# Loading the first x of a gated recurrence from a copy without pads

**Profile.** The page is one execution under the profiler, slowest core; times in us unless marked ns, Lnnn a source line. Parts: engine busy times, 40 slices in busy tenths (PEclk is TensorE's granted clock), DMA queues, the critical chain, the costliest instruction groups (busy, mean ns, idle before and its releaser), DMA issues.

```text
span 142.5 us, 1920 instructions; the slowest of 8 cores (141.2 to 142.5 us)
## 1 busy us (share of the span) xinstructions
PE 135.6 (95%) x586; PEld 109.1 (77%) x586; DVE 118.0 (83%) x106; ACT 85.3 (60%) x96; POOL 25.4 (18%) x40
## 2 busy tenths in 40 slices
PE   6998999999999999999999999999999999999960
PEld 2385888888888888888888888888888888888840
DVE  0517956699799699799899879879999999999894
ACT  3218669999999999987969859858711320000000
POOL 7100041006015025022040030020022202242000
PEclk9999999999999999999999999999999999999999
DMA  3999917995999998999518237317008989999923
GB/s 66 232 204 342 318 35 241 262 338 92 164 204 234 165 230 184 184 213 234 151 66 141 100 70 139 148 9 141 7 0 132 166 82 86 160 137 160 188 90 140
DMA packets 7066, 22.29 MB, mean 156 GB/s; under 512 B 1040, under 2 KB 1552, under 8 KB 6288
## 3 DMA queue, kind: packets, MB, share of 16 engines
q0 software_dynamic: 3024, 13.69, 53.7%
q1 hardware_dynamic: 4032, 8.48, 18.3%
HBM read 14.77 MB, written 7.40 MB: 156 GB/s over the span
## 4 chain that ended last, share of the span: by engine, by line
PE 86%; DMA 6%; DVE 2%; issue 2%; SPq 1%; ACT 1%; DVEq 1%; ACTq 0%
PE logits L772 27%; PE logits L770 27%; PE logits L771 27%; PE logits L731 6%; DMA x_tile<-x_rows_dram 6%; DVE retain L589 1%; DVE retain L635 1%; DVEq L59 0%; ACT wg_high L381 0%; ACT x_high L358 0%; DVE x_tile L635 0%; SPq L231 0%; SPq L241 0%; SPq L242 0%; SPq L239 0%
## 5 line engine op out<-in xcount | busy, mean ns | idle before, releaser
L770 PE MATMUL logits<-x_high,wg_high 128*128 128x512 f32 x108 | 42.0, 389 | 0.0
L771 PE MATMUL logits<-x_low,wg_high 128*128 128x512 f32 x108 | 42.0, 389 | 0.0
L772 PE MATMUL logits<-x_high,wg_low 128*128 128x512 f32 x108 | 42.0, 389 | 0.0
L770 PE MATMUL logits<-x_high,wc_high 128*128 128x512 f32 x64 | 24.9, 389 | 0.0
L771 PE MATMUL logits<-x_low,wc_high 128*128 128x512 f32 x64 | 24.9, 389 | 0.0
L772 PE MATMUL logits<-x_high,wc_low 128*128 128x512 f32 x64 | 24.9, 389 | 0.0
L772 PEld LDWEIGHTS logits<-x_high,wg_low 128*128 128x128 f32 x108 | 20.3, 188 | 4.2
L771 PEld LDWEIGHTS logits<-x_low,wg_high 128*128 128x128 f32 x108 | 20.3, 188 | 4.2
L770 PEld LDWEIGHTS logits<-x_high,wg_high 128*128 128x128 f32 x108 | 20.3, 188 | 4.1
L543 DVE TENSOR_TENSOR_SCAN state<-retain,start_at 128x1032 f32<-128x1032 f32 x8 | 18.5, 2307 | 2.9 <-ACT retain L406 2.9
L553 DVE TENSOR_TENSOR_SCAN total<-retain,ones_at 128x516 f32<-128x516 f32 x16 | 19.4, 1215 | 0.0
(11 more groups left out here) (59 smaller groups left out, 161.8 us busy)
## 6 DMA issues: line engine op xcount, KB each, us to landing
state<-x_rows_dram POOLq DMA_DIRECT2D x8, 516.0 KB, 6.6
out_dram<-state SPq DMA_DIRECT2D x6, 516.0 KB, 5.0
x_high<-x_dram POOLq DMA_DIRECT2D x2, 1024.0 KB, 9.1
x_low<-x_dram POOLq DMA_DIRECT2D x2, 1024.0 KB, 10.8
weight<-w_gates_dram SPq DMA_DIRECT2D x7, 256.0 KB, 7.2
out_dram<-state POOLq DMA_DIRECT2D x3, 516.0 KB, 7.0
x_tile<-x_rows_dram SPq DMA_DIRECT2D x4, 258.0 KB, 8.1
state<-x_rows_dram SPq DMA_DIRECT2D x2, 516.0 KB, 7.5
```

Source lines behind the costliest of these rows:

```text
L770: nc.tensor.matmul(bank[:, :], high, xh, start=c == 0, stop=False)
L771: nc.tensor.matmul(bank[:, :], high, xl, start=False, stop=False)
L772: done = nc.tensor.matmul(bank[:, :], low, xh, start=False, stop=c == KC - 1)
```

**Timings so far.**

| what | before |
|---|---|
| median of 3 runs | 146.07 us (146.03 to 147.21) |
| profiled execution: its own time / span of its slowest core | 144.12 us / 142.5 us |
| spans of the 8 cores | 141.2 to 142.5 us |
| TensorE (PE) busy | 135.6 us, 95% |
| VectorE (DVE) busy | 118.0 us, 83% |
| ScalarE (ACT) busy | 85.3 us, 60% |
| GpSimd (POOL) busy | 25.4 us, 18% |
| share of PE in the chain that ended last | 86%; DMA 6% |

**Computes.**

```python
# x: (128 batch, 128 time, 512 dim), f32; W_*: (512, 512); hidden starts at cond (128, 512)
f = sigmoid(x @ W_f.T + b_f)
i = sigmoid(x @ W_i.T + b_i)
s = f + i + 1e-8
info = (i / s) * (x @ W_h.T + b_h)
log_ret = log(f / s + 1e-8)
log_cum = cumsum(log_ret, time)
scaling = exp(log_cum[last] - shifted(log_cum))
out = x + cumsum(scaling * info, time) + exp(log_cum) * cond
```

**Patch.** The first group's x comes from a new input `x_first`, in which the 128 rows of 512 values of a transfer follow each other in DRAM, and the second group's from `x_second`, with rows of 1024 values. The casts read plain rows. The pads that the second group's load used to bring as zeros into `state[:, 2:4]` are now set by GpSimd, and VectorE waits for that before it writes gated candidates there.

```diff
             for c in range(KC):
-                sp.dma_start(x_tile[:, c, :], x_rows[0, :, c, :]).then_inc(first_x_loaded[c], 16)
+                sp.dma_start(x_tile[:, c, 0:TOK], x_first[c]).then_inc(first_x_loaded[c], 16)
...
         def second_x(i):
-            return flat(state[:, 2 + i, :, :])
+            return flat(state[:, 2 + i, :, :])[:, 0 : 2 * TOK]
...
                 sp.dma_start(
-                    second_x(i), flat(x_rows[1, :, 2 * i : 2 * i + 2, :])
+                    second_x(i), x_second[i]
                 ).then_inc(second_x_loaded[i], 16)
...
                 add_x(k)
+                if k == 0:
+                    pool.wait_ge(x_low_ready, KC + 2)
+                    nc.gpsimd.memset(
+                        state[:, 2:4, :, :].rearrange("p k j (b s) -> p (k j b) s", s=PAD)[:, :, 0:1], 0.0
+                    ).then_inc(pads_ready, 1)
...
-                nc.scalar.copy(steps(x_high[:, 0, c, :]), behind_pads(x_tile[:, c, :])).then_inc(x_high_ready, 1)
+                nc.scalar.copy(steps(x_high[:, 0, c, :]), steps(x_tile[:, c, 0:TOK])).then_inc(x_high_ready, 1)
...
             def info_slot_freed(k):
+                if k < 2:
+                    dve.wait_ge(pads_ready, 1)
...
+        dram("x_first", (KC, P, TOK)),
+        dram("x_second", (2, P, 2 * TOK)),
...
+    first = np.ascontiguousarray(xs[:, 0].reshape(CORES, P, KC, TOK).transpose(0, 2, 1, 3))
+    second = np.ascontiguousarray(xs[:, 1].reshape(CORES, P, 2, 2 * TOK).transpose(0, 2, 1, 3))
```

More of the change, by code:

```diff
@@ L54, with build @@
 assert TIME == P and TOK == 512 and KC == HC == GB == 4 and DIM == HIDDEN
-def build(nc, x, x_rows, w_gates, w_cand, bias_in, cond_in, out, out_last):
+def build(nc, x_first, x_second, x, x_rows, w_gates, w_cand, bias_in, cond_in, out, out_last):
     ctx = ExitStack()
@@ L118, in build @@
         start_ready = sem("start_ready")
+        pads_ready = sem("pads_ready")
         first_x_high = sem("first_x_high")
@@ L367, in split_second @@
                 nc.scalar.copy(
-                    second_half(x_high, 0), behind_pads(second_x(0))
+                    second_half(x_high, 0), steps(second_x(0))
                 ).then_inc(x_high_ready, 1)
@@ L471, in first_high @@
                 nc.vector.tensor_copy(
-                    steps(x_high[:, 0, 0, :]), behind_pads(x_tile[:, 0, :])
+                    steps(x_high[:, 0, 0, :]), steps(x_tile[:, 0, 0:TOK])
                 ).then_inc(first_x_high, 1)
@@ L480, in first_low @@
                 nc.vector.tensor_tensor(
-                    steps(x_low[:, 0, c, :]), behind_pads(x_tile[:, c, :]),
+                    steps(x_low[:, 0, c, :]), steps(x_tile[:, c, 0:TOK]),
                     steps(x_high.bitcast(F32)[:, 0, c, :]), ALU.subtract,
@@ L489, in second_high @@
                 nc.vector.tensor_copy(
-                    second_half(x_high, 1), behind_pads(second_x(1))
+                    second_half(x_high, 1), steps(second_x(1))
                 ).then_inc(x_high_ready, 1)
@@ L495, in second_low @@
                 nc.vector.tensor_tensor(
-                    second_half(x_low, i), behind_pads(second_x(i)), second_half(x_high.bitcast(F32), i),
+                    second_half(x_low, i), steps(second_x(i)), second_half(x_high.bitcast(F32), i),
                     ALU.subtract,
@@ L835 @@
         {
+            "x_first_dram": first[k], "x_second_dram": second[k],
             "x_dram": late[k], "x_rows_dram": rows[k], "w_gates_dram": gates, "w_cand_dram": cand,
```

**Effect.** Run time went down by 1.1%.

| what | before | after |
|---|---|---|
| median of 6 executions each, us | 145.74 (144.27 to 147.21) | 143.79 (143.59 to 143.95) |
| ratio, 95% interval | | 0.989 (0.986 to 0.992) |
| profiled execution: its time / span, us | 144.12 / 142.5 | 143.82 / 142.0 |
| its own time less the span | 1.6 | 1.8 |
| PE / DVE / ACT / POOL busy, us | 135.6 / 118.0 / 85.3 / 25.4 | 135.4 / 118.2 / 85.2 / 25.4 |

The kernel became 1.1% faster, 1.95 us by the medians. The two profiled executions differ by only 0.3 us, since the one of before was shorter than all six timed ones.

What follows compares the result with a forecast made beforehand. The first 20 us were held by loads and casts feeding the first matmuls, then TensorE runs gapless. 146.07 less about 0.3, at best less 0.68 and a few tenths: predicted 145.8 us, range 144.9 to 146.7.

Steps and rivals of the forecast that it cites:

- Only the start of TensorE's unbroken run can move the end: From 12.26 us TensorE runs without a gap to the end, so only an earlier or later start moves the end.
- The packets stay as many, and their bytes hardly fall: SyncE's queue keeps 2448 packets for 17 transfers; bytes fall 16 in 2064, 0.8%, under 0.1 us of a 7.85 us load.
- Gapless reading brings x chunk 1 0.1 to 0.5 us sooner: First group's load of x chunk 1, landing at 10.8 us, was estimated to land 0.1 to 0.5 us sooner.
- At best the 0.68 us of TensorE's wait and a few tenths: Largest gain: TensorE's 0.68 us wait at 12.26 us and a few tenths, off 146.07; expected gain about 0.3.
- GpSimd's fill is off the path: Fill of 16 columns after the first add of x, far from TensorE's waits; VectorE needs pads only at gate stage's end.
- The strongest risk, that reading one solid block makes the cores collide: Eight cores' x reads collide or land 1.5 us later, moving TensorE's run, ending at 147.6 us; slower by over 1%: 0.04.

**Why the prediction was wrong.**

The main cause of the outcome is how the first group's x lay in DRAM: in the kernel before, the 128 rows of each of its loads lay 8256 bytes apart. More of its packets stalled (17.9% of them took over 200 ns, against 7.3% of those of the weights, whose rows are close, and 9.7% of the same packets of x when their rows are close too), SyncE's queue moved the first loads more slowly on every core, and TensorE, which then runs without a break to the end, began that run later. In about half of the executions one or two cores had a span of 143.4 to 144.1 us, where the others took at most 142.7. The change gave 143.79 us instead of 145.74, ratio 0.989 (0.986 to 0.992), and putting the first group's x alone into close rows gave 143.63. Of the gain, 0.4 to 0.7 us is shown to belong to the distance between the rows, as told below. The number that shows the queue's part: as a mean of the eight cores, SyncE comes to the second group's loads at 8.7 to 8.8 us with close rows (four kernels), and at 10.3 to 10.7 us with rows 8256 bytes apart (three kernels with x so placed, and one with the weights so placed at 10.6).

- *Only the start of TensorE's unbroken run can move the end.* Right. From the first matmul of the loop inside that run (line L770 before, L779 after) to the end of the span it was 122.0 us before (142.5 less 20.54), 121.9 after (142.0 less 20.11) and 121.9 with the weights' rows spread (144.8 less 22.89). The gain, like the loss, lies ahead of that matmul.
- *The packets stay as many, and their bytes hardly fall.* Right, 2448 both times. The median packet is the same too, 85 and 84 ns.
- *Gapless reading brings x chunk 1 0.1 to 0.5 us sooner.* The mechanism was right, the size too small: 0.74 us as a mean of the cores (9.68 to 8.94). The forecast priced the load by its bytes and took the rest from no row; the stalled packets, 13.0% over 200 ns before and 9.7% after, were not looked at. The loads of the weights behind x gain as well, as they stand in the same queue.
- *At best the 0.68 us of TensorE's wait and a few tenths.* This is the step that failed. The 0.68 us was read from one execution that took 144.12 us, and was taken off a median of 146.07, which gave 145.8 us and 144.9 as the lower bound; 143.79 was measured. In the profiled pair the change did what the sum said, 144.12 to 143.82, by 0.3 us. But the median execution of before was about 1.6 to 2 us longer than the one with the profile, and the change removed that excess too: the timed executions shrank from 144.27 to 147.21 to 143.59 to 143.95. The recorded spans say where the excess lies. In 16 of 30 further executions of the kernel before, one or two cores took 143.4 to 144.1 us while the others took at most 142.7; in the six after the change no core took more than 142.3. (With the first x alone in close rows it was one core in one of five executions, 143.8 us, so such a core is not bound to the far rows of the first x.) With 121.9 us from the loop's first matmul to the end, such a core comes to it at about 21.5 to 22.2 us, an estimate, where the slowest core of the profile came at 20.54. No such core of the kernel before was traced, so what held it stays open. The nearest one traced is in the kernel with the first x as before and the second x alone from close rows: a core of 143.3 us, where the first load of x landed late, TensorE waited 0.83 us for it and then ran pairs of matmuls in 1.05 us instead of 0.62 to 0.67 until 9 us, and which came to the loop at 21.36 us.
- *GpSimd's fill is off the path.* Right: 0.47 us at 32 us. Changing the second group's load and the pads alone gave 144.34 us, ratio 0.998 (0.994 to 1.002).
- *The strongest risk, that reading one solid block makes the cores collide.* It did not happen: no execution of the changed kernel took more than 143.95 us. Spread rows are the bad case. With the gate weights' rows put 8256 bytes apart and x left close, the kernel took 147.13 us, ratio 1.017 (1.008 to 1.027).

Neither the pads in the rows nor a small gap costs. Rows of 2064 bytes without gaps took 143.49 us, and rows of 2048 bytes that lie 2112 apart 143.57. Rows of 2048 bytes that lie 8256 apart took 144.19 us: 0.7 above the first of these on the same chip, where the ranges don't touch, and 0.4 above the changed kernel, from which it differs by the distance alone but which was timed in another set. That is what distance is shown to cost. The kernel before took 145.36 us beside them. From it to the rows of 2048 bytes that lie 8256 apart there are two steps. Moving the second group's x alone into close rows gave 144.34 us, 1.0 less by the medians but with a ratio, 0.998 (0.994 to 1.002), that is not clear of the noise. Taking the pads out of the first x's rows and giving it an input of its own, still 8256 apart, gave 0.15 less, inside the scatter. So whether the second x's distant rows add something while the first's are distant too, or whether that difference is scatter, stays open; with the first x close they cost nothing that can be seen (143.63 us). Lateness of the queue isn't the whole either: with rows of 2048 bytes 8256 apart it came to the second x as late as before, at 10.4 us, and yet none of nine executions had a core above 142.8 us. Why far rows stall packets is open too; no other distance between 2112 and 8256 bytes, or above, was run. The Trainium skill, page "DMA: Bandwidth & Descriptors", section "Latency and other measured facts", reports that copies of tiles of 128 rows of 16 KiB between tensors in DRAM lose rate when the rows lie at large powers of two apart (207 GB/s at 512 KiB, 103 at 4 MiB) and advises to pad the distance or to lay tiles out contiguously. This case agrees with the second advice at a distance of 8256 bytes, which is no power of two: the queue moved 1.96 MB in its first 9 us with rows so far apart and 2.14 with close ones.

**What to carry to other kernels.**

Where a kernel waits for its first loads, lay each transfer's rows close together in DRAM: here 16 bytes of padding or 64 bytes of gap cost nothing, and 6 KB between rows did. In this case the host makes the copy, outside the measured time. Before a bound is read from a trace, compare the profiled execution's own time with the median: if it is two microseconds shorter, the waits in it are not those of the usual execution, and what a change to the loads can win goes by the spread. Look at the spans of all cores in every execution, and at the time at which the issuing queue gets through its list; here that told close rows from far ones on every core, where single waits of TensorE did not.

**What the runs showed of the hardware.**

- The stalled packets, not the ordinary ones, differ between close and far rows: the median stayed at 84 to 85 ns in all eight kernels, while the mean was 122 to 128 ns with everything close and 134 to 143 ns with x or the weights spread. In one queue and one execution, 17.9% of the packets of the far rows of x took over 200 ns and 7.3% of those of the close rows of weights.
- SyncE issued the first seven loads (two of 128 KB, the others of about 256 KB) in 0.38 to 0.44 us each on every core. The eighth took as little in most kernels and up to 2.92 us with the weights' rows spread, the ninth up to 2.16 us in the kernel before. We read the longer ones as waiting for the loads ahead.
- A late load can cost more than its wait: with the weights' rows spread, 2.27 us of idle TensorE on one core were followed by a granted clock of 0.50 (1.2 of 2.4 GHz) between 12 and 14 us, worth some 1.5 us more. Three other cores of that execution idled for 1.97 to 2.07 us and kept a clock of 1.00. Waits of 0.7 us in the kernel before were followed by none such (clock 1.00 in the stretch from 12 to 20 us on that core).
